# A graph layer whose preamble is put in another order: first rows in two transfers, powers ahead of Pool's other work, step tables last, the turn of the source numbers sooner

## The chip, the core and the metric

The kernel runs on one core of one Trainium2 chip. The metric is the device time of one execution in microseconds. The engines are named as in the profile: PE (TensorE, with PEld for its weight loads), DVE (VectorE), ACT (ScalarE), POOL (GpSimd) and SP (SyncE, here only a queue that issues transfers).

## What is computed

One layer of a graph network over 6250 nodes of 256 features and 100000 edges sorted by destination, in float32. The reference, cut to what matters here:

```
edge_index = jnp.stack([src, dst])
xn = _layernorm(x, axis=-1)
x = x + gnn(xn, W, att_src, att_dst, bias, edge_index) + mix(xn[None], ...)[0]
x = x + ffn(_layernorm(x, axis=-1)[None], ...)[0]
# gnn:
h = (x @ W).reshape(N, HEADS, F_HEAD)
a_src = jnp.einsum('nhf,hf->nh', h, att_src); a_dst = jnp.einsum('nhf,hf->nh', h, att_dst)
e = leaky_relu(a_src[src] + a_dst[dst], 0.2)
alpha = exp(e - e_max[dst]) / denom[dst]
out = segment_sum(alpha[:, :, None] * h[src], dst, num_segments=N)
```

`mix` is a linear attention over all nodes, and `ffn` a mixture of two chosen experts out of eight.

## The kernel before

Everything is written out by hand: five instruction streams (`sp`, `pool`, `act`, `pe`, `dve`), each executed in the order in which it is written, and semaphores between them. The nodes are 49 tiles of 128 rows. Three stages follow one another.

**The preamble**, which the change is about, runs from 0 to about 82 us. SP loads x in lots of tiles (the list `LOADS`). For each lot g, DVE takes mean and variance (`statistics(g)`, L1276 to L1281), POOL raises the variance to the power -1/2 (`deviation(g)`, L584), and DVE subtracts and multiplies (`normalize(g)`, L1287). As DVE and POOL execute in order, DVE has nothing to do while POOL works on the power, unless some other piece is written between `statistics` and `normalize`. PE turns the normalised tiles two by two (`turn(r)`, L963, pair r), ACT copies them out of PSUM (`keep_turned`, L735), PE multiplies them by the weights (`project(i)`, L971, tile i), ACT copies the product out (`h_out`, L743), SP stores it four tiles at a time into the table in HBM (`store_table`, L485), and POOL keeps the 16 scores of each node (`keep(g)`, L615). The ring `ht` has room for 16 tiles, so `h_out(16)` waits for the first store of the table.

The weights for the scores need `headatt`, four short DVE operations (L1328) on the 256 numbers of each of the two attention vectors, which are loaded into `attc`.

Between these stand the pieces that count edges: POOL writes constants (iotas, memsets, semaphore `const`), DVE finds at which step each destination block begins (`last_destinations`, `moved_steps`, `tiles_of_steps`, `tables_of_steps`), PE helps with three sets of small products (`count_blocks` after pair 5, `sum_moved` after pair 9, L981 to L984, and `turn_srcs`, L992, which turns the source numbers of the edges). POOL splits two bias rows into bf16 parts (`in_parts`, L606 to L609), copies the identity beside the scores (`eyes`, L623) and gathers rows of destinations (`row_gathers`, L619).

**The edge loop** (82 to about 1090 us) takes 196 lots of 512 edges in 244 steps. POOL gathers rows of the table for each lot (L668), the first one as soon as the last store of the table has landed. **The dense tail** (to the end) is the experts' work. Neither is touched by the change.

What orders the preamble is thus the written order of each stream. The few lines of the PE stream that set its pace:

```
for r in range(PAIRS + 1):
    project(2 * r)
    ...
    if r + 2 <= PAIRS:
        turn(r + 2)
    if r == 9:
        sum_moved()
    if r == 20:
        turn_srcs()
```

## Time and profile before

| what | us |
|---|---|
| median of 3 runs (1488.17 to 1490.71) | 1488.51 |
| the profiled execution, its own time | 1486.04 |
| its span, first to last instruction | 1483.8 |
| start of the first gather from the table (end of the preamble) | 81.92 |

The profile is of one execution. Its span lies 2.24 us under its own time, and its own time 2.47 us under the median of the runs. Busy shares over the whole span: PE 86%, DVE 65%, POOL 63%, ACT 34%. These mix three stages; for the change only the first 82 us are of interest, and in them who waits for whom.

### The profile page before, as it was taken

Reading aid. Unit: us, or ns where it says so; the run is one execution under the profiler, and the core shown is the slowest. Engines: PE = TensorE matmul, PEld = TensorE weight load, DVE = VectorE, ACT = ScalarE, POOL = GpSimd, SP = SyncE. Lnnn points to the kernel's source line nnn. Section 1 sums busy time; section 2 is a strip of 40 time slices with the busy share of each in tenths; the row PEclk is TensorE's granted clock in tenths of the full one; section 3 lists DMA queues with packets and bytes.
Section 4 is the critical chain, followed back from the end, with each engine's and each line's share of the span. In section 5 each row is a group of like instructions: output and inputs, shape, how many; then the busy total and the mean of one; then the engine's idle time right before and its main releaser. Section 6 shows DMA issues by size and latency. Waiting matters only on the chain.

```text
span 1483.8 us, 26978 instructions
## 1 busy us (share of the span) xinstructions
PE 1271.7 (86%) x5880; PEld 934.2 (63%) x5881; DVE 961.8 (65%) x2596; ACT 500.3 (34%) x1443; POOL 933.6 (63%) x1048
## 2 busy tenths in 40 slices
PE   7957677867888788989889999999867999999997
PEld 5735565655666666767667777777624666766765
DVE  7765556656766667877888888888895342342342
ACT  3633223323333333433334334434356112112111
POOL 4767777777777777777777777777583332232331
PEclk9978989999999999999999999999989999999999
DMA  9955565656566665655666666656402000000000
GB/s 282 311 150 148 148 151 151 154 146 151 157 152 155 151 160 132 165 148 154 161 159 154 161 151 167 156 155 169 106 1 64 14 25 18 18 21 17 18 25 17
DMA packets 128188, 183.41 MB, mean 124 GB/s; under 512 B 29347, under 2 KB 102964, under 8 KB 128116
## 3 DMA queue, kind: packets, MB, share of 16 engines
q0 software_dynamic: 37792, 106.28, 28.1%
q10 hardware_dynamic: 48444, 44.82, 12.5%
q1 hardware_dynamic: 41912, 31.87, 7.0%
q8 instruction: 14, 0.23, 0.1%
q14 instruction: 26, 0.21, 0.0%
HBM read 162.78 MB, written 20.51 MB: 124 GB/s over the span
## 4 chain that ended last, share of the span: by engine, by line
PE 39%; POOL 16%; DMA 15%; issue 14%; DVE 12%; DVEq 2%; SPq 1%; ACT 1%; POOLq 0%; ACTq 0%
POOL work L668 14%; DMA work<-table,idx 14%; PE bank L1240 11%; PE bank L1058 9%; PE joint L1250 6%; PE bank L1250 6%; DVE work L1423 3%; PE bank L1140 2%; PE bank L1112 2%; DVE held L1287 1%; PE joint L1048 1%; DVE work L1559 1%; DVE held L1552 1%; DVE work L1276 1%; DVE work L1402 1%
## 5 line engine op out<-in xcount | busy, mean ns | idle before, releaser
L668 POOL DMA_INDIRECT work<-table,idx x782 | 742.4, 949 | 244.4 <-issue 224.8
L1058 PE MATMUL bank<-work 128*128 128x264 f32 x1952 | 508.9, 406 | 29.5 <-DVE work L1423 29.3
L1058 PEld LDWEIGHTS bank<-work 128*128 128x128 f32 x1952 | 375.9, 198 | 109.0 <-issue 46.9
L1423 DVE TENSOR_TENSOR work<-work,bank 128x1024 f32<-128x1024 f32 x244 | 297.1, 1218 | 17.1 <-ACT bank L787 8.5
L785 ACT ACTIVATE work<-work 128x32 f32<-128x32 f32 x244 | 55.9, 229 | 616.9 <-DVE work L1416 612.4
L1048 PE MATMUL joint<-parts,work 128*128 x976 | 118.8, 246 | 125.7 <-ACT work L779 124.7
L1048 PEld LDWEIGHTS joint<-parts,work 128*128 128x128 bf16 x976 | 73.3, 100 | 208.0 <-issue 197.1
L1240 PE MATMUL bank<-held,work 128*128 (+1 forms) x416 | 170.5, 568 | 0.7 <-DVE work L1629 0.7
L945 ACT ACTIVATE work<-bank,work 128x512 f32<-128x512 f32 (+1 forms) x104 | 68.7, 661 | 267.0 <-PE bank L1240 266.5
L1412 DVE TENSOR_TENSOR work<-work,ads 128x32 f32<-128x32 f32 x244 | 46.9, 192 | 150.6 <-SPq L511 140.4
L715 POOL TENSOR_TENSOR work<-work,half 128x1 f32<-128x1 f32 x49 | 35.3, 721 | 171.1 <-DVE work L1657 167.4
L779 ACT COPY work<-joint 128x512 f32<-128x512 f32 x244 | 138.0, 565 | 9.0 <-DVE ads L1407 9.0
L1430 DVE TENSOR_TENSOR held<-held,bank 128x264 f32 x244 | 103.6, 424 | 53.3 <-PE bank L1058 34.4
L1240 PEld LDWEIGHTS bank<-held,work 128*128 128x128 f32 x416 | 76.5, 190 | 87.6 <-issue 86.9
L1650 DVE TENSOR_TENSOR work<-joint,work 128x256 f32<-128x256 f32 x25 | 10.6, 425 | 160.3 <-PE joint L1250 160.2
L1250 PE MATMUL joint<-work 128*128 128x256 f32 (+1 forms) x400 | 88.8, 378 | 0.0
L1402 DVE TENSOR_SCALAR work<-work,place 128x512 bf16<-128x512 bf16 x244 | 88.1, 361 | 0.0
L1407 DVE TENSOR_REDUCE ads<-joint 128x64 f32<-128x192 f32 x244 | 85.5, 350 | 2.4 <-PE joint L1048 2.4
L709 POOL TENSOR_TENSOR work<-work 128x256 f32<-128x256 f32 x49 | 35.7, 728 | 79.2 <-DVE work L1642 79.2
L1250 PEld LDWEIGHTS joint<-work 128*128 128x128 f32 (+1 forms) x400 | 75.3, 188 | 16.3 <-issue 5.7
L1250 PE MATMUL bank<-work 128*128 128x256 f32 x384 | 85.1, 378 | 0.0
L1250 PEld LDWEIGHTS bank<-work 128*128 128x128 f32 x384 | 72.6, 189 | 10.6
(228 smaller groups left out, 1503.2 us busy)
## 6 DMA issues: line engine op xcount, KB each, us to landing
work<-dst_rows ACTq DMA_DIRECT2D x244, 128.0 KB, 3.5
work<-table,idx POOLq DMA_INDIRECT x782
table<-work SPq DMA_DIRECT2D x12, 528.0 KB, 5.6
xn_d<-held SPq DMA_DIRECT2D x6, 1024.0 KB, 7.8
work<-xn_d ACTq DMA_DIRECT2D x24, 256.0 KB
work<-in_x_dram ACTq DMA_DIRECT2D x24, 256.0 KB
out_dram<-work SPq DMA_DIRECT2D x48, 128.0 KB, 1.7
held<-in_x_dram SPq DMA_DIRECT2D x4, 1024.0 KB, 10.0
```

The costliest lines, as they stand in the source:

```text
L668: pool.indirect_dma_start(out=gath[:, QUAD * j + t, :], out_offset=None, in_=table[:, :], in_offset=bass.IndirectOffsetOnAxis(ap=idx[:, BO ...
L779: act.copy(oh[j % 4], aside[:, :, PART:ASIDE]).then_inc(oh_made, 1)
L785: act.activation(ev, eu[j % 2], ACT.Relu).then_inc(eu_pos, 1)
L945: act.activation(hT[:, k, 0:n], bank[k % 4][:, 0:n], ACT.Gelu, bias=b1s[:, k:k + 1]).then_inc(hid_out, 1)
L1048: last = pe.matmul(aside[:, t, :], oht[j % 2][:, t, :], parts[:, bass.ds(b, ASIDE)], start=True, stop=True)
L1058: last = pe.matmul(bank[SUMS[j % 2]][:, 0:ROW], oh[j % 4][:, t, :], wgt[j % 2][:, t, :], start=(t == 0), stop=(t == QUAD - 1))
L1240: last = pe.matmul(bank[k % 4][:, 0:n], w1s[:, e, c, j * P:j * P + P], xTv[:, c, bass.ds(4 * P * g, n)], start=(c == 0), stop=(c == C - 1))
L1250: last = pe.matmul(bank[4 + t][0:min(P, n - t * P), 0:D], hT[:, k, t * P:min(t * P + P, n)], w2s[:, k, :], start=(k == 0), stop=(k == EJ - 1))
L1402: dve.tensor_scalar(oht[j % 2], dlr[:, QUAD * (j % 4):QUAD * (j % 4) + QUAD, :], place[:], None, ALU.is_equal).then_inc(oht_made, 1)
L1407: dve.tensor_reduce(ads_bank(j), of, AX_X, ALU.add).then_inc(ads_made, 1)
L1423: dve.tensor_mul(w, h, p_bank(j).unsqueeze(3).broadcast_to([P, QUAD, HEADS, FH])).then_inc(weighed, 1)
L1430: dve.tensor_add(sums, sums, bank[SUMS[j % 2]][:, 0:ROW]).then_inc(added, 1)
```

## The change

Eight edits, all in the preamble. The first lot of four tiles becomes two lots of two, so that all later lots have a number one higher. The two attention vectors are loaded from ACT's queue instead of SP's. On DVE, `headatt` stands behind `normalize(0)` instead of ahead of it, and the step tables stand behind the last `normalize` instead of ahead of the 33rd tile's lot. The last two lots' statistics are taken together. On POOL, some iotas change places with powers, the split of the first bias row moves ahead of the power of tiles 24 to 31, the last tile's power moves ahead of the second half of the row gathers, and the `eyes` are made in a row instead of one after each `keep`. On PE, `turn_srcs` stands behind pair 21 instead of pair 20.

```
-LOADS = [(4 * g, 4) for g in range(4)] + [(16 + 8 * g, 8) for g in range(4)] + [(NT - 1, 1)]
+LOADS = [(0, 2), (2, 2)] + [(4 * g, 4) for g in range(1, 4)] + [(16 + 8 * g, 8) for g in range(4)] + [(NT - 1, 1)]
...
@@ pool
             deviation(0)
             link(pool.memset(zeros[:], 0.0))
             link(pool.iota(place[:], ...))
+            deviation(1)
             link(pool.iota(bnum, ...))
             link(pool.iota(bthr, ...))
-            deviation(1)
-            link(pool.iota(step1, ...))
             link(pool.iota(kcol, ...))
             deviation(2)
+            link(pool.iota(step1, ...))
+            deviation(3)
...
-            deviation(5)
             pool.wait_ge(wts, 16 * WEIGHTS)
             in_parts(bks, bk_parts)
+            deviation(6)
             keep(2)
...
             eyes(0, 7)
-            deviation(6)
+            deviation(7)
+            keep(4)
+            keep(5)
             pool.wait_ge(setup_dve, 8)
             pool.wait_ge(padded, 32)
-            keep(4)
             row_gathers(range(0, 4))
-            deviation(7)
-            keep(5)
+            keep(6)
+            deviation(8)
+            deviation(9)
+            keep(7)
             row_gathers(range(4, SC))
-            deviation(8)
-            for g in range(6, QUADS):
+            keep(8)
+            for k in range(1, EYES):
+                eyes(7 * k, 7 * k + 7)
+            for g in range(9, QUADS + 1):
                 keep(g)
-                eyes(7 * (g - 5), 7 * (g - 4))
-            keep(QUADS)
@@ act, ahead of all else (taken from sp)
+                for k, w in enumerate((g_as, g_ad)):
+                    act.dma_start(attc[:, k, :], w.rearrange("(m h) f -> (h f) m", m=C)).then_inc(att_in, 16)
@@ pe
-                if r == 20:
+                if r == 21:
                     turn_srcs()
@@ dve
             statistics(0)
+            normalize(0)
             dve.wait_ge(const, 4)
             dve.wait_ge(att_in, 32)
             (headatt)
-            normalize(0)
-            for g in range(1, 4):
+            for g in range(1, 5):
                 statistics(g)
                 normalize(g)
...
-            normalize(6)
+            normalize(7)
+            statistics(8)
+            statistics(9)
+            normalize(8)
+            normalize(9)
             tables_of_steps()
-            for g in range(7, len(LOADS)):
-                statistics(g)
-                normalize(g)
```

In the listings below, line numbers are those of each kernel; behind the first edits those of the changed kernel are off by a few (L1276 is L1281 there, L1287 is L1292, L584 is L582). `work` is the scratch area with statistics and constants, and `held` holds x and its normalised form.

DVE at the start of the program, before: statistics of four tiles, `headatt` (L1328), four tiles normalised.

```order
L1276 BN_STATS work<-held 128x6 x4
L1279 BN_AGGR work<-work 128x2 x4
L1281 TENSOR_SCALAR work<-work 128x4
L1328 TENSOR_SCALAR work<-kbmask,work 128x8 x4
L1287 TENSOR_SCALAR held<-held,work 128x256 x4
```

And in the changed kernel, the same four tiles:

```order
L1281 BN_STATS work<-held 128x6 x2
L1284 BN_AGGR work<-work 128x2 x2
L1286 TENSOR_SCALAR work<-work 128x2
L1292 TENSOR_SCALAR held<-held,work 128x256 x2
L1334 TENSOR_SCALAR work<-kbmask,work 128x8 x4
L1281 BN_STATS work<-held 128x6 x2
L1284 BN_AGGR work<-work 128x2 x2
L1286 TENSOR_SCALAR work<-work 128x2
L1292 TENSOR_SCALAR held<-held,work 128x256 x2
```

The round of statistics, power and normalisation is now made twice for the four tiles, and `headatt` no longer stands where DVE waits for a power.

POOL around the power of tiles 24 to 31, before (the second power below is that of tiles 24 to 31; `half` holds the exponent):

```order
L584 TENSOR_TENSOR work<-work,half 128x8
L615 COPY aa<-work 128x4x16
L633 CAST work<-work 128x896
L584 TENSOR_TENSOR work<-work,half 128x8
L606 CAST work<-work 65x256
L607 COPY bk_parts<-work 1x256
```

And now:

```order
L582 TENSOR_TENSOR work<-work,half 128x8
L614 COPY aa<-work 128x4x16
L632 CAST work<-work 128x896
L605 CAST work<-work 65x256
L606 COPY bk_parts<-work 1x256
L608 TENSOR_TENSOR work<-work 65x256
L605 CAST work<-work 65x256
L606 COPY bk_parts<-work 1x256
L608 TENSOR_TENSOR work<-work 65x256
L605 CAST work<-work 65x256
L606 COPY bk_parts<-work 1x256
L582 TENSOR_TENSOR work<-work,half 128x8
```

The eight operations that split the first bias row, and the wait for all weights ahead of them, moved to the front of that power.

POOL around the last tile's power (the one on 128x1), before:

```order
L619 DMA work<-dst_pad,work 128x128 x4
L584 TENSOR_TENSOR work<-work,half 128x1
L615 COPY aa<-work 128x4x16
L623 CAST parts<-ident 128x7x128
L615 COPY aa<-work 128x4x16
```

And now:

```order
L582 TENSOR_TENSOR work<-work,half 128x8
L582 TENSOR_TENSOR work<-work,half 128x1
L614 COPY aa<-work 128x4x16
L618 DMA work<-dst_pad,work 128x128 x4
L614 COPY aa<-work 128x4x16
L622 CAST parts<-ident 128x7x128 x6
```

Four gathers and the copies of the identity now stand behind the last power, with no `eyes` right after it.

## Rows read from the trace of the kernel before

**Rows 1.** Chain that ended last, 60 to 83 us: start us, us, what.

```profile
68.60 5.42 DVE held L1287
...
74.06 0.44 PE bank L963 x2
...
77.70 3.39 DMA table<-work
...
81.92 1.04 POOL work L668
```

**Rows 2.** Engines' busy time by stretch: us, PE, PEld, DVE, ACT, POOL, clock, DMA, GB/s.

```profile
42.36:77.30 34.94, 34.07 (x174) 27.50 (x173) 25.76 (x73) 24.81 (x49) 24.36 (x39) 1.00 0.85 283
```

**Rows 3.** PE in order of time: start us, us, instructions, [idle before <- releaser].

```profile
31.74 0.66 PE L963 MATMUL bank<-ident,held 128*128 128x128 f32 x4 [0.53 <-DVE held L1287]
...
39.17 1.06 PE L981 MATMUL joint<-work,ones 48*1 48x256 f32 x2
...
42.37 2.10 PE L971 MATMUL bank<-wg,held 128*128 128x272 f32 x8
...
45.19 1.18 PE L971 MATMUL joint<-wg,held 128*128 128x272 f32 x4 [0.28 <-ACT held L735]
...
61.20 2.00 PE L971 MATMUL bank<-wg,held 128*128 128x272 f32 x8
63.60 0.66 PE L963 MATMUL bank<-ident,held 128*128 128x128 f32 x4 [0.41 <-DVE held L1287]
64.10 1.08 PE L971 MATMUL joint<-wg,held 128*128 128x272 f32 x4
...
66.37 2.00 PE L971 MATMUL bank<-wg,held 128*128 128x272 f32 x8
...
71.92 2.00 PE L971 MATMUL bank<-wg,held 128*128 128x272 f32 x8
...
74.34 1.08 PE L971 MATMUL joint<-wg,held 128*128 128x272 f32 x4
```

**Rows 4.** DVE and POOL in order of time, the first four tiles.

```profile
4.24 1.41 DVE L1276 BATCH_NORM_STATS2 work<-held 128x6 f32<-128x256 f32 x4 [4.12 <-DMA held<-in_x_dram]
5.68 0.38 DVE L1279 BATCH_NORM_AGGREGATE work<-work 128x2 f32<-128x6 f32 x4
...
6.43 1.03 POOL L584 TENSOR_TENSOR work<-work,half 128x4 f32<-128x4 f32 x1 [2.30 <-DVE work L1281]
6.76 0.63 DVE L1328 TENSOR_SCALAR work<-kbmask,work 128x8 f32<-128x8 f32 x4 [0.49 <-DMA work<-in_L_gnn_att_dst_dram]
...
7.50 1.38 DVE L1287 TENSOR_SCALAR held<-held,work 128x256 f32<-128x256 f32 x4
```

**Rows 5.** Busy time by stretch, as in Rows 2, while the first loads arrive.

```profile
2.50:4.20 1.70, 0.00 (x0) 0.00 (x0) 0.00 (x0) 0.00 (x0) 1.47 (x7) 1.00 1.00 350
```

**Rows 6.** DVE and POOL in order of time, lots of eight tiles and the bias split.

```profile
30.27 3.35 DVE L1287 TENSOR_SCALAR held<-held,work 128x256 f32<-128x256 f32 x8 [1.74 <-POOL work L584]
...
38.79 0.59 POOL L606 CAST work<-work 65x256 bf16<-65x256 f32 x1
...
39.27 4.08 DVE L1287 TENSOR_SCALAR held<-held,work 128x256 f32<-128x256 f32 x8 [0.15 <-POOL work L584]
...
43.26 0.23 POOL L615 COPY aa<-work 128x64 f32<-128x64 f32 x1
...
62.81 2.76 DVE L1287 TENSOR_SCALAR held<-held,work 128x256 f32<-128x256 f32 x8 [1.80 <-POOL work L584]
```

**Rows 7.** SP's issue of gamma in order of time.

```profile
29.41 0.36 SPq L471 DMA_DIRECT2D gam<-in_L_ffn_gamma_dram  x1
```

**Rows 8.** DMA issues, 0 to 82 us: count, KB each, median us to landing.

```profile
gam<-in_L_ffn_gamma_dram SPq DMA_DIRECT2D x1, 128.0 KB, 4.8
```

**Rows 9.** Who waited for whom, 0 to 82 us: us in total, times, longest.

```profile
DVE held L1287 <- POOL work L584: 13.0, 8, 3.4
...
ACT work L743 <- DMA table<-work: 5.8, 1, 5.8
```

More of the change, by code:

```diff
@@ L438, in _ @@
             sp.dma_start(wg[:, :, 0:D], gW.rearrange("(c p) f -> p c f", p=P)).then_inc(wg_in, 16)
-            with nc.allow_non_contiguous_dma(reason="256 numbers"):
-                for k, w in enumerate((g_as, g_ad)):
-                    sp.dma_start(attc[:, k, :], w.rearrange("(m h) f -> (h f) m", m=C)).then_inc(att_in, 16)
             load_x(1)
             load_x(2)
+            load_x(3)
             with nc.allow_non_contiguous_dma(reason="the last destination of each lot of edges"):
                 sp.dma_start(ld_i, dst[0:WHOLE * QUAD * P].rearrange("(t e) -> e t", e=QUAD * P)[QUAD * P - 1:QUAD * P, :]).then_inc(ld, 16)
-            load_x(3)
             load_x(4)
+            load_x(5)
             def pad(k, a, b, done):
@@ L458, in _ @@
             sp.dma_start(srcs_i[rows:rows + 1, SRC - 1, 0:EDGES % P], src[EDGES // P * P:EDGES].rearrange("(p e) -> p e", p=1)).then_inc(srcs_in, 16)
-            for g in range(5, len(LOADS)):
+            for g in range(6, len(LOADS)):
                 load_x(g)
@@ L588, in _ @@
             link(pool.iota(place[:], [[0, 1]], base=0, channel_multiplier=1, allow_small_or_imprecise_dtypes=True))
+            deviation(1)
             link(pool.iota(bnum, [[0, 1]], base=1, channel_multiplier=1, allow_small_or_imprecise_dtypes=True))
             link(pool.iota(bthr, [[0, 1]], base=P, channel_multiplier=P, allow_small_or_imprecise_dtypes=True))
-            deviation(1)
-            link(pool.iota(step1, [[1, KW], [0, QUAD]], base=0, channel_multiplier=0, allow_small_or_imprecise_dtypes=True))
             link(pool.iota(kcol, [[P, SC]], base=0, channel_multiplier=1, allow_small_or_imprecise_dtypes=True))
             deviation(2)
+            link(pool.iota(step1, [[1, KW], [0, QUAD]], base=0, channel_multiplier=0, allow_small_or_imprecise_dtypes=True))
+            deviation(3)
             link(pool.iota(iota_f[:], [[1, P]], base=0, channel_multiplier=0, allow_small_or_imprecise_dtypes=True))
@@ L623, in eyes @@
                 pool.tensor_copy(partv[:, a:b, PART:ASIDE], ident[:].unsqueeze(1).broadcast_to([P, b - a, P])).then_inc(eyes_made, 1)
-            deviation(3)
+            deviation(4)
             keep(0)
@@ L629, in _ @@
             link(pool.memset(bsum_parts[:], 0.0))
-            deviation(4)
+            deviation(5)
             keep(1)
@@ L751, in zero @@
                              zeros[:, 0:(NT * ROW - (NT - 1) * D) // 3].unsqueeze(1).broadcast_to([P, 3, (NT * ROW - (NT - 1) * D) // 3])).then_inc(zeroed, 1)
+            with nc.allow_non_contiguous_dma(reason="256 numbers"):
+                for k, w in enumerate((g_as, g_ad)):
+                    act.dma_start(attc[:, k, :], w.rearrange("(m h) f -> (h f) m", m=C)).then_inc(att_in, 16)
             act.wait_ge(wg_turned, 1)
@@ L1329, in _ @@
             last.then_inc(headatt_made, 1)
-            normalize(0)
-            for g in range(1, 4):
+            for g in range(1, 5):
                 statistics(g)
                 normalize(g)
-            statistics(4)
+            statistics(5)
             last_destinations()
-            normalize(4)
-            statistics(5)
-            moved_steps()
             normalize(5)
             statistics(6)
+            moved_steps()
+            normalize(6)
+            statistics(7)
             tiles_of_steps()
-            normalize(6)
+            normalize(7)
[3 more added lines that the diff above has]
+            normalize(9)
             tables_of_steps()
-            for g in range(7, len(LOADS)):
-                statistics(g)
-                normalize(g)
             dve.wait_ge(srcs_turned, 1)
```

## The prediction

> **What bounds the kernel now.** I read the page first, then the chain of work that ended last inside the first 82 us, then PE in order of time, because a chain names one path and not how much slack the next one has.
>
> The chain looks like an invitation. It goes through DVE's last normalisation, a single tile that stands there for 5.42 us, then through PE's last turn at 74.06, the last store of the table (77.70, landing 3.39 us later) and the first gather at 81.92 [rows 1]. The list of waits agrees: DVE's normalisations waited 13.0 us in eight times for POOL's powers, the longest 3.4 us [rows 9]. Read alone, that says the preamble is bound by DVE and POOL.
>
> PE says otherwise. From 42.36 to 77.30 it is busy 34.07 of 34.94 us [rows 2]. One pair of tiles costs PE 2.27 us when nothing holds it (64.10 to 66.37), and its work is given: at 42.37 it takes up pair 10 of 24, and fourteen pairs at 2.27 plus the last single tile and the turn of the source numbers fill the stretch [rows 3]. Above the stated cadence I find three excesses: 42.37 to 45.19 is 2.82, so 0.55 over; 61.20 to 64.10 is 2.90, so 0.63 over, of which 0.41 is shown as a wait for DVE; and 71.92 to 74.34 is 2.42 where the single last tile needs only half a turn of 0.66, so up to 0.45 over (2.42 - 2.27 + 0.3), and at the least 0.14 (74.06 less the end at 73.92) [rows 1, 3]. So everything DVE and POOL could give back after 42 us is worth 1.6 us at most. Before that, PE did follow DVE: its turn of tile 16 at 31.74 had waited for DVE's normalisation of tiles 16 to 23 that began at 30.27, and from 31.74 to 39.17 and through `sum_moved` to 42.37 PE goes on without a gap in these rows [rows 3, 6]. The preamble is therefore "DVE until tile 16, then PE". Any delay of DVE ahead of tile 16 moves PE's whole remaining work; any gain of DVE behind it is nearly all idle time.
>
> **The front, which gets longer.** Before, DVE had all four first tiles normalised at 7.50 + 1.38 = 8.88 [rows 4]. In the changed kernel:
> - The first transfer is 256 KB instead of 512. The stretch 2.50 to 4.20 moves 350 GB/s [rows 5], so half the bytes are 0.75 us, and DVE starts at 4.24 - 0.75 = 3.5. Bound: 4.24 if the halved transfer lands no sooner.
> - From landing to the start of the power took 6.43 - 4.24 = 2.19. Two tiles fewer take off half of 1.41 and half of 0.38, leaving 1.29. The power of four tiles took 1.03 [rows 4]; for two I have no row, between half (0.52) and all of it; I take 0.75. With 0.04 to hand over and half of 1.38 for the normalisation, a round is 1.29 + 0.79 + 0.69 = 2.77.
> - Two rounds are 5.54. `headatt` (0.63) was made while POOL worked on the power (6.76, inside 6.43 to 7.46) [rows 4]; it now stands between the rounds with nothing beside it and costs its 0.63 in full.
> - 3.5 + 5.54 + 0.63 = 9.7, against 8.88: DVE is 0.8 us later at tile 4. Bounds: +0.3 (powers at 0.52) to +2.1 (transfer no earlier, powers at 1.03).
>
> From tile 4 to tile 16 the two orders are alike where it matters: the long iota of the step numbers still follows the power of tiles 4 to 7, so it collides with the same normalisation as before. SP gains the issue of two short transfers and gets one more, nothing that DVE waits for.
>
> **Tiles 16 to 31.** The split of the first bias row now stands ahead of the power of tiles 24 to 31. It took 38.79 to 43.26, 4.47 us [rows 6], and starts when the weights are in. Gamma, issued behind them on the same queue at 29.41, landed 4.8 us later, so they are in by 34.2 [rows 7, 8]. POOL is then done by 38.7 and the power is at most some 0.7 us late; PE wants tile 24 only after pair 10, two us after 42.37, and DVE began these tiles at 39.27, so about 3 us of slack cover it. If the weights came later than 37 the cover would be gone, and each us more would cost one. What does cost is the overlap: eight tiles beside this sort of POOL work took 4.08, and 2.76 beside gathers [rows 6], 1.32 more, a third of the overlap. Here about 1 us of tiles 16 to 23 (shifted by 0.8, ending at 34.4) lies beside the split: +0.3 on DVE, which passes through the moved steps to `sum_moved`. Bounds 0 and 1.3.
>
> At this spot a page speaks against the change. The Trainium skill ("SBUF — State Buffer", Who interferes with whom) says that DVE in a two-port mode and GpSimd take a shared port pair in turn and that the loser blocks for the whole instruction. The trace shows both faces: the third of above, and one tile that sat 5.42 us beside five copies of the identity [rows 1]. By the row the overlap costs 0.3; by the page's rule it would cost the full 1.0 to 1.3. I leave that as a rival.
>
> **The back, which gives something back.** The excess of 0.55 at 42.37 stems from ACT, which waited 5.8 us for the first store of the table [rows 9] and not for PE; when PE comes 1.1 us later ACT has caught up, so the 0.55 is absorbed. The 0.63 at 63.60 goes away if tiles 40 to 47 are normalised only 0.41 us sooner: the step tables no longer stand ahead of their statistics, and 4.47 us of the split no longer stand in front of the power before, where DVE's longest wait of 3.4 us was. The 0.45 at 74 goes away if the last tile is normalised before 73.9: its power no longer stands behind four gathers and no `eyes` follow it, so it should come about ten us sooner. The step tables and the later `turn_srcs` then fall into idle time of DVE; on PE the latter is the same work one pair later. The tail (last product to store to first gather, 77.3 to 81.92) is unchanged.
>
> **Sum.** +0.8 +0.3 -0.55 -0.63 -0.45 = -0.5 us at the first gather (81.4). The edge loop starts from there whole, so the span is 1483.3 and the profiled execution 1485.5. That execution was 2.5 us under the median of the runs; on the median it is **1488.0**. Worst ends of the terms: 0.3 - 1.63 = -1.3, and 2.1 + 1.3 - 0.55 - 0.41 - 0.14 = +2.3.
>
> **Rivals.**
> - *The chain is right (faster).* The 5.42 us tile shrinks to 0.35, the powers come sooner, and PE could follow. For it: rows 1 and 9. Against it: PE's cadence. It needs PE's pair to be shorter than 2.27 when its inputs are early. It would give 5.1 + 0.6 - 0.8, about -5: **1483.6**.
> - *The 256 numbers come late (slower).* DVE now waits for both attention vectors in between its first two rounds, in order, and everything to tile 16 is queued behind. They are fetched as 4-byte pieces from ACT's queue beside x. Before, they held DVE until 6.7 [rows 4]; now they are wanted at 3.5 + 2.77 = 6.3. Landing as before costs 0.4 and decides nothing; from 9.8 on the kernel is slower by over 3 us. At a landing of 11: 4.7 - 0.5, **1492.7**. The Trainium skill ("DMA: Bandwidth & Descriptors", Issuing engines are not separate DMA queues) says that transfers of all issuers interleave on the same 16 DMA engines, so a queue of their own does not put them ahead of x; the trace's stretch at full rate agrees that they would share.
> - *Full blocking (no measurable change).* Overlap at 1.3 instead of 0.3: **1489.0**.
>
> **Chances.** The forecast 0.76, the chain 0.10, late numbers 0.07, full blocking 0.07. About 0.2% (3 us) is what a measurement of this kernel can tell from no change; so faster 0.10, same 0.83, slower 0.07. The likeliest case's own range is 1486.7 to 1490.8 by the terms. Below it the range goes on towards the chain's case and takes in that the runs themselves lay 2.5 us apart: **1485.0 to 1490.8**.
>
> **What the changed profile would show.** DVE's first tile-4 statistics at about 9.7; PE's turn of tile 16 near 32.5 and pair 10 near 43.4; from there no wait on DVE, 2.27 us a pair; DVE's last normalisation near 61 with 0.35 us for the tile; the first gather at 81 to 82. I am wrong if PE's turn of tile 16 comes at or before 31.7, if PE shows gaps behind 46, or if the loop, though unchanged, takes a different time than from 81.92 to the end before.

## The result, and the profile after

The changed kernel takes 1491.34 us (median of 22 runs, 1487.77 to 1495.69), the kernel before beside it 1488.80 us (22 runs, 1487.34 to 1491.19). The ratio is 1.0017, 95% interval 1.0009 to 1.0024: slower by 2.5 us, between 1.3 and 3.6. The prediction was 1488.0 us and "no measurable change"; the time lies 0.5 us above its range. Beside e9 to e11 two executions ran at a lower granted clock (1666.79 us at 0.743 and 1579.35 us at 0.832, where the others have 0.95 to 0.97), and these two are in no ratio.

The title says that the turn of the source numbers comes sooner. It is the other way round: `turn_srcs` stands one pair later (behind pair 21), and PE makes it at 71.80 instead of 68.64 us.

DVE at the start of the program, in order of time (start us, us, what):

```profile
4.14 0.76 DVE L1281 BATCH_NORM_STATS2 work<-held 128x6 f32<-128x256 f32 x2 [4.01 <-DMA held<-in_x_dram]
...
6.29 0.73 DVE L1292 TENSOR_SCALAR held<-held,work 128x256 f32<-128x256 f32 x2 [0.91 <-POOL work L582]
6.95 0.62 DVE L1334 TENSOR_SCALAR work<-kbmask,work 128x8 f32<-128x8 f32 x4
7.48 0.74 DVE L1281 BATCH_NORM_STATS2 work<-held 128x6 f32<-128x256 f32 x2
...
9.60 0.73 DVE L1292 TENSOR_SCALAR held<-held,work 128x256 f32<-128x256 f32 x2 [0.89 <-POOL work L582]
10.25 1.40 DVE L1281 BATCH_NORM_STATS2 work<-held 128x6 f32<-128x256 f32 x4
```

Half of the bytes arrived hardly sooner than all of them had (DVE starts on them at 4.14 against 4.24 [rows 4]), and the statistics of tile 4 start at 10.25, where they started at 8.79 before. A power of two tiles took POOL 0.72 us:

```profile
5.54 0.72 POOL L582 TENSOR_TENSOR work<-work,half 128x2 f32<-128x2 f32 x1 [1.41 <-DVE work L1286]
```

DVE from tile 16 on. The rows that answer to it are 30.27, 39.27 and the last normalisation at 68.60 [rows 1, 6]:

```profile
31.72 3.96 DVE L1292 TENSOR_SCALAR held<-held,work 128x256 f32<-128x256 f32 x8 [1.74 <-POOL work L582]
...
41.33 4.49 DVE L1292 TENSOR_SCALAR held<-held,work 128x256 f32<-128x256 f32 x8 [0.15 <-POOL work L582]
...
59.17 3.27 DVE L1292 TENSOR_SCALAR held<-held,work 128x256 f32<-128x256 f32 x9 [1.06 <-POOL work L582]
```

PE in order of time, against [rows 3]:

```profile
33.19 0.66 PE L968 MATMUL bank<-ident,held 128*128 128x128 f32 x4 [0.53 <-DVE held L1292]
...
41.23 1.06 PE L986 MATMUL joint<-work,ones 48*1 48x256 f32 x2 [0.57 <-DVE work L1307]
...
44.43 2.10 PE L976 MATMUL bank<-wg,held 128*128 128x272 f32 x8
46.36 0.60 PE L968 MATMUL bank<-ident,held 128*128 128x128 f32 x4
46.80 1.08 PE L976 MATMUL joint<-wg,held 128*128 128x272 f32 x4
```

PE is 1.45 us late at the turn of tile 16, 2.06 at `sum_moved` and at pair 10, 1.61 at pair 11. The last product of the preamble ends at 77.78, where it ended at 77.25: 0.53 us late. PE no longer stops on the way, as the stretch shows (columns as in [rows 2]):

```profile
41.20:77.80 36.60, 36.55 (x193) 29.77 (x193) 23.76 (x78) 25.18 (x48) 24.18 (x38) 1.00 0.88 287
```

And who waited for whom in the first 82 us, against [rows 9]: the wait for powers fell from 13.0 to 9.6 us and its longest piece from 3.4 to 1.7. ACT's longest wait for a store of the table fell from 5.8 to 3.2.

```profile
DVE held L1292 <- POOL work L582: 9.6, 9, 1.7
...
ACT work L745 <- DMA table<-work: 3.7, 2, 3.2
```

The first gather:

```profile
81.56 0.97 POOL L670 DMA_INDIRECT work<-table,idx  x1 [3.10 <-DMA table<-work]
```

It comes 0.36 us sooner than before [rows 1]. So this one execution has the first gather where the forecast put it (81.4), but by luck: PE's last product ends 0.53 us later than before, where the forecast wanted it 0.5 sooner, and the stretch from there to the gather, which was to stay as it was, took 3.78 us instead of 4.67. Inside it, the last store of the table landed 2.52 us after its issue instead of 3.39 [rows 1]:

```profile
78.23 2.52 DMA table<-work
```

The span is 1488.0 where the other's was 1483.8. The 4.1 us stand in stages that the change doesn't touch: the edge loop from first gather to last add took 994.6 us against 993.2, and from the experts' first product to the end 348.9 against 345.9. The second one has a visible cause. Busy time by stretch around the experts' start, changed kernel:

```profile
1136.00:1144.00 8.00, 6.10 (x14) 3.09 (x15) 0.16 (x1) 2.91 (x7) 0.00 (x0) 0.64 0.87 263
```

and the kernel before:

```profile
1136.00:1144.00 8.00, 7.29 (x22) 3.64 (x23) 0.16 (x1) 3.21 (x6) 0.00 (x0) 1.00 0.81 235
```

The column after POOL is TensorE's granted clock: 0.64 against 1.00. In the changed kernel it lay at 0.5 (1.2 GHz of 2.4) for 6.8 us from 1138.3, after PE had waited for ACT and DVE between short products. Whether that belongs to the change or to the one execution could not be read from two profiles, so the experiments begin there.

### The profile page after: what moved, and what is told of

It reads as the page before. It is cut to its first block, busy times and chain, and to the rows that moved or that the text cites. A ratio compares the mean times of both kernels' runs of the same rounds, so it can differ in the third digit from the quotient of the medians.

```text
span 1488.0 us, 26982 instructions
## 1 busy us (share of the span) xinstructions
PE 1269.7 (85%) x5880; PEld 931.9 (63%) x5881; DVE 958.5 (64%) x2597; ACT 500.8 (34%) x1443; POOL 932.9 (63%) x1049
## 4 chain that ended last, share of the span: by engine, by line
PE 41%; POOL 17%; issue 15%; DMA 12%; DVE 12%; DVEq 1%; ACT 1%; SPq 0%; POOLq 0%; ACTq 0%
POOL work L670 16%; DMA work<-table,idx 12%; PE bank L1245 11%; PE bank L1063 10%; PE joint L1255 6%; PE bank L1255 6%; DVE work L1429 3%; PE bank L1145 2%; PE bank L1117 2%; PE bank L976 1%; PE joint L1053 1%; DVE work L1565 1%; DVE held L1558 1%; DVE work L1481 1%; DVE held L1292 1%
## 5 line engine op out<-in xcount | busy, mean ns | idle before, releaser
L1245 PE MATMUL bank<-held,work 128*128 (+1 forms) x416 | 173.5, 576 | 0.9 <-DVE work L1635 0.9
L711 POOL TENSOR_TENSOR work<-work 128x256 f32<-128x256 f32 x49 | 35.7, 729 | 78.9 <-DVE work L1648 78.9
```

What stands on the lines that cost most here:

```text
L1245: last = pe.matmul(bank[k % 4][:, 0:n], w1s[:, e, c, j * P:j * P + P], xTv[:, c, bass.ds(4 * P * g, n)], start=(c == 0), stop=(c == C - 1))
```

## The experiments

Each ratio below is to the kernel before, timed beside that run. The sets (e1 to e4, e5 to e8, e9 to e11, e12) were timed apart, so across sets ratios are compared and not medians. The table gives instants of each profile in us: PE's turn of tile 16, pair 11's first product, the end of the preamble's last product, the first gather, the last add of the edge loop, the experts' first product and the span.

| kernel | tile 16 | pair 11 | product ends | gather | last add | experts | span |
|---|---|---|---|---|---|---|---|
| before | 31.74 | 45.19 | 77.25 | 81.92 | 1075.1 | 1137.9 | 1483.8 |
| changed | 33.19 | 46.80 | 77.78 | 81.56 | 1076.2 | 1139.1 | 1488.0 |
| e1 changed again | 34.31 | 48.94 | 79.91 | 85.88 | 1078.8 | 1141.7 | 1487.6 |
| e2 before again | 31.90 | 47.89 | 79.17 | 83.05 | 1077.0 | 1140.3 | 1487.9 |
| e3 front undone | 31.72 | 46.74 | 77.72 | 81.53 | 1074.1 | 1136.9 | 1482.8 |
| e4 front alone | 33.28 | 47.96 | 78.93 | 84.07 | 1080.3 | 1144.4 | 1490.3 |
| e5 vectors on SP | 32.93 | 48.49 | 79.62 | 85.34 | 1077.9 | 1142.2 | 1488.1 |
| e6 queue alone | 32.96 | 47.10 | 78.83 | 84.70 | 1084.7 | 1149.0 | 1494.9 |
| e7 tail filled | 31.69 | 46.39 | 77.37 | 81.20 | 1074.9 | 1138.3 | 1484.2 |
| e8 sum in two | 31.64 | 46.69 | 77.77 | 83.67 | 1076.3 | 1139.7 | 1487.3 |
| e9 DVE ahead | 29.22 | 45.47 | 76.45 | 81.41 | 1076.7 | 1140.1 | 1486.0 |
| e10 and early store | 29.99 | 45.45 | 77.20 | 82.88 | 1076.4 | 1140.5 | 1486.4 |
| e11 before, filled | 31.65 | 46.27 | 77.25 | 82.35 | 1076.9 | 1140.3 | 1486.2 |
| e12 store alone | 31.64 | 47.35 | 78.92 | 82.76 | 1079.7 | 1143.0 | 1491.2 |

**e1 and e2: both kernels once more, unedited.** How much of the difference is the execution?

> The changed kernel once more, for a second record of where TensorE's granted clock falls. Theory A (the loss is work: the front of the preamble costs PE some time and the rest of the program hands it on) expects this profile to lie within 1 us of the first one at every stage: tail start near 1139, span near 1488. Theory B (the loss is where the clock happens to fall) expects the first gather at 81.5 within 0.3 us again, but a span that differs by one or two times 1.5 to 3.5 us from 1488, with the difference in stretches of half clock at other places (the fall at 1138 to 1145 absent or elsewhere). Timed against before: +1.3 to +3.6 us under both.

> The kernel before, unchanged, as a null. Its ratio to itself must be 1 within the interval. Theory A expects a profile like the first (span 1483.8 within 1 us). Theory B expects the span to move by some us with the places of half clock, as for the changed kernel.

Measured: e1 1492.27 us, ratio 1.0015 (1.0001 to 1.0030); e2 1489.42 us, ratio 0.9995 (0.9979 to 1.0010). The loss repeats over many runs, but single profiles scatter by more: the same kernel has spans of 1483.8 and 1487.9, and the changed kernel has its first gather at 81.56 and at 85.88. Neither theory had expected that: e1's span is that of the first profile within 0.4 us, but its first gather comes 4.3 us later and its last add and its experts 2.6. The fall of the clock at the experts does not follow the change: e1 has none between 1096 and 1485 us, and e2 has two (1130 to 1134 and 1140 to 1145). e1's late turn of tile 16 is the clock too, for DVE began that tile only 0.2 us later than in the first profile (31.92 against 31.72). The clock lay at its lower level from about 31.1 to 34.5 us:

```profile
30.76 3.76 PE L976 MATMUL bank<-wg,held 128*128 128x272 f32 x8
```

In the first profile these eight products took 2.10. In the preamble, PE of e2 in order of time, and its stretch:

```profile
40.65 2.67 PE L984 MATMUL bank<-ones,work 48*128 48x1 f32 x16
43.25 4.00 PE L971 MATMUL bank<-wg,held 128*128 128x272 f32 x8
47.04 1.06 PE L963 MATMUL bank<-ident,held 128*128 128x128 f32 x4
47.89 1.38 PE L971 MATMUL joint<-wg,held 128*128 128x272 f32 x4
```

```profile
41.70:48.50 6.80, 6.80 (x22) 5.63 (x23) 6.26 (x25) 3.91 (x7) 5.98 (x14) 0.50 1.08 368
```

The same stretch of the first profile of the same program:

```profile
41.70:48.50 6.80, 6.52 (x36) 5.38 (x36) 6.08 (x25) 5.86 (x12) 5.92 (x13) 1.00 1.08 366
```

The clock fell while PE made the one-column products of `sum_moved`; the eight products of pair 10 took 4.00 us instead of 2.10 [rows 3], and pair 11 started 2.7 us later. Of the fourteen profiles of the table, eleven show such a fall between 40 and 49 us; only the first profiles of the two kernels and e8 have the clock at 1.00 there. In e2, e10 and e12 it lasts 6.8 us, in the other eight 3.4, and e1 and e5 have another one at 31 to 35 us. From pair 11 to the end of the last product every profile but one takes 30.97 to 31.75 us; the kernel before in its first profile took 32.06. The 1.1 us that the prediction wanted back (0.63 + 0.45) are in that one execution alone. Elsewhere PE already comes late to pair 11, and from there the stretch is within 0.8 us of what it is in the changed kernel, also in e2, e4, e11 and e12, which lack the back of the change.

**e3: the front undone, the back kept** (first lot of four, vectors on SP, `headatt` ahead of `normalize(0)`).

```
-LOADS = [(0, 2), (2, 2)] + [(4 * g, 4) for g in range(1, 4)] + ...
+LOADS = [(4 * g, 4) for g in range(4)] + ...
```

> The changed kernel with its front undone: first four tiles in one transfer, the attention vectors on SP's queue, their DVE work ahead of the first normalisation; all else as changed. DVE then begins the statistics of tile 4 at 8.8 again instead of 10.25, PE's turn of tile 16 comes at 31.8 instead of 33.2, its last product of the preamble 1.5 to 2 us sooner than in the changed kernel (75.8 to 76.3 instead of 77.8). Theory A: 1.5 to 2 us below the changed kernel, so within +-1 us of before or up to 1 below. Theory B: the median falls by less than that or by more, as the clock has it; no relation to the 1.5 to 2 us.

Measured: 1490.70 us, ratio 1.0001 (0.9990 to 1.0012). PE's turn of tile 16 is back at 31.72, and the loss is gone within the interval. The last product, expected at 75.8 to 76.3, ends at 77.72: pair 10 ran at the lower clock (3.77 us instead of 2.10). The whole back of the change (powers ahead, tables last, `turn_srcs` one pair later) is worth nothing that this shows, though the 0.5 us of the forecast would be too little to see in this interval.

**e4: the front alone, on the kernel before.**

```
-LOADS = [(4 * g, 4) for g in range(4)] + ...
+LOADS = [(0, 2), (2, 2)] + [(4 * g, 4) for g in range(1, 4)] + ...
...
+                    act.dma_start(attc[:, k, :], ...).then_inc(att_in, 16)
...
+            normalize(0)
             dve.wait_ge(const, 4)
```

> The kernel before with the front alone: two transfers of two tiles, attention vectors on ACT's queue, their DVE work between the two rounds. Tile 4 at 10.3 on DVE, PE's turn of tile 16 at 33.2, and none of the stalls behind given back. Theory A: PE ends the preamble 1.2 to 2 us later than before, so +1 to +2.5 us. Theory B: the same shift in the preamble, but a median that need not follow it.

Measured: 1492.83 us, ratio 1.0014 (1.0003 to 1.0026), the loss of the whole change. Its DVE is that of the changed kernel to 0.1 us (the view ends at 11 us, inside the second row):

```profile
9.68 0.74 DVE L1289 TENSOR_SCALAR held<-held,work 128x256 f32<-128x256 f32 x2 [0.89 <-POOL work L582]
10.33 1.07 DVE L1278 BATCH_NORM_STATS2 work<-held 128x6 f32<-128x256 f32 x3
```

The intervals of e3 and e4 overlap (up to 1.0012 and from 1.0003), so it is the two together with the trace (tile 16 at 31.72 and 33.28) that put the loss in the front. How the delay travels is seen best where the clock fell for the same time. With one fall of 3.4 us, the last product ends at 77.72, 77.37 and 77.25 with the old front (e3, e7, e11) and at 78.93 and 78.83 with a late one (e4, e6): 1.4 us apart, as are their turns of tile 16 (31.7 against 33.28 and 32.96). So where the slack is taken, the delay goes nearly whole to the end of PE's work.

**e5: the changed kernel with the vectors on SP's queue, behind the weights of the layer. e6: the kernel of e3 with only the vectors moved to ACT's queue.** These ask why the halved transfer came at 4.14 and not at 3.5.

```
-                    act.dma_start(attc[:, k, :], ...).then_inc(att_in, 16)
+                    sp.dma_start(attc[:, k, :], ...).then_inc(att_in, 16)
```

> The changed kernel with the attention vectors back on SP's queue behind the weights (and ahead of the second transfer of x). If the 4-byte pieces on ACT's queue are what kept the halved first transfer from landing sooner (4.14 instead of the 3.5 that I forecast, against 4.24 whole), DVE starts here at 3.5 and waits for the vectors behind its first normalisation, until about 6.6; tile 4 at 9.8 to 10.1 instead of 10.25. Rival: the transfer's time is its start-up and not its bytes; then DVE starts at 4.1 here too. Time: within 0.5 us of the changed kernel under both, since the second round and the exposed vectors' work remain.

> The kernel with the front undone (first four tiles in one transfer, vectors' work under the first power), but with the vectors loaded from ACT's queue. It tells the queue from the split. Theory: the queue alone costs DVE at most what the first transfer lands later (0 to 0.7 us), and the split with its second round the rest: tile 4 at 8.8 to 9.5, PE's turn of tile 16 at 31.8 to 32.4. Rival: the queue is the whole loss; then turn 16 at 33.2.

Measured: e5 1490.95 us, ratio 1.0008 (0.9999 to 1.0017); e6 1491.12 us, ratio 1.0009 (0.9996 to 1.0021). The first statistics of e5, and of e6:

```profile
3.49 0.76 DVE L1281 BATCH_NORM_STATS2 work<-held 128x6 f32<-128x256 f32 x2 [3.36 <-DMA held<-in_x_dram]
...
9.99 1.40 DVE L1281 BATCH_NORM_STATS2 work<-held 128x6 f32<-128x256 f32 x4
```

```profile
5.45 1.41 DVE L1279 BATCH_NORM_STATS2 work<-held 128x6 f32<-128x256 f32 x4 [5.32 <-DMA held<-in_x_dram]
...
10.01 1.40 DVE L1279 BATCH_NORM_STATS2 work<-held 128x6 f32<-128x256 f32 x4
```

DVE starts on the 256 KB at 3.49 when they are alone, as forecast; beside the vectors at 4.14. It starts on the 512 KB alone at 4.24 [rows 4], beside them at 5.45. The last column of the stretch while x arrives says why, in GB/s: changed, then e5, then e6, against 350 in [rows 5].

```profile
2.50:4.20 1.70, 0.00 (x0) 0.00 (x0) 0.06 (x1) 0.56 (x1) 1.47 (x7) 1.00 0.74 194
```

```profile
2.50:3.50 1.00, 0.00 (x0) 0.00 (x0) 0.01 (x1) 0.00 (x0) 0.85 (x6) 1.00 1.08 378
```

```profile
2.50:5.40 2.90, 0.00 (x0) 0.00 (x0) 0.00 (x0) 0.61 (x1) 1.49 (x7) 1.00 0.79 200
```

But e5 also shows that the sooner start gives little: the second pair's statistics begin at 7.21 and tile 4 at 9.99, 0.26 us before the changed kernel. From landing to tile 4 it takes 6.50 us, where one round of four tiles took 4.55 (4.24 to 8.79). It is 0.39 more than the 6.11 of the changed kernel: DVE pauses for 0.1 us before `headatt` (6.48) and before the second pair's statistics (7.21), where the changed kernel starts the next operation 0.1 us before the last one ends. The view names no releaser for pauses so short. For e6 the expectation failed at tile 4 (8.8 to 9.5, measured 10.01) and at tile 16 (31.8 to 32.4, measured 32.96). So the split with its second round makes tile 4 late by 1.20 us, the queue alone by 1.22, and both together by 1.46: the vectors on ACT's queue cost 1.22 us beside the whole transfer and 0.26 beside the split one. On the clock of the whole kernel, neither e5 nor e6 is distinguishable from e1 or from before.

**e7: the kernel of e3 with PE's idle time ahead of the experts filled.** The added turns of the identity go to a bank that nothing reads.

```
+            def fill(n):
+                for _ in range(n):
+                    pe.transpose(bank[1][:, 0:P], ident[:], ident[:])
...
+                    if g >= EARLY - 1:
+                        fill(2)
...
+            fill(4)
             pe.wait_ge(route_dve, ROUTE - 1)
...
+            fill(4)
             pe.wait_ge(route_dve, ROUTE)
```

> The kernel with the front undone, and 4x4 to some 40 idle turns of the identity on TensorE between the last turns of y and the experts' first product, into a bank that nothing reads. Nothing in the results changes. Theory B (the granted clock fell at 1130 to 1145 in three of six profiles, once costing the experts' start 3.1 us, because TensorE has pauses there): no fall between 1095 and 1480 here, 1 to 1.5 us off the median and the slowest executions gone. Rival: the fall has nothing to do with the pauses, or the turns delay the chain of y by as much: no gain, or up to +1 us.

Measured: 1487.26 us, ratio 0.9990 (0.9971 to 1.0010). Its profile has no fall at the experts, and first product to end is 345.9 us; but e3 had none either. The ratio is 0.0011 under that of e3 (1.6 us), on intervals that overlap: pointing the expected way, not shown. The slowest executions, expected to go, did not: one of the twelve took 1501.95 us.

**e8: the kernel of e3 with the sixteen one-column products of `sum_moved` one pair later**, so that a pair of full-sized products stands between the two halves of the block. It asks whether the clock then falls less often.

```
+            def columns_moved():
                 for c in range(SC):
...
+                if r == 10:
+                    columns_moved()
```

> The kernel with the front undone, and the block of small products behind pair 9 in two: the rows behind pair 9, the eight columns behind pair 10. Theory: the granted clock fell in four of five profiles near 42 us because this block (3.2 us with one column or 48 rows at a time) keeps TensorE nearly idle; each fall costs the PE-bound rest of the preamble 1 to 2.7 us. In two halves with a pair between them the fall should be rarer: product of tile 22 at 45.2 to 46 instead of 46.7 to 47.9, 1 to 2 us off the median. Rival: the fall is set by the total over a longer stretch and comes anyway: no gain.

Measured: 1490.67 us, ratio 1.0005 (0.9992 to 1.0018). The clock stays at 1.00 from 41.7 to 48.5 us in its profile, but so it does in two profiles with the block whole, and pair 11, expected at 45.2 to 46, starts at 46.69. PE in order of time:

```profile
42.35 2.10 PE L974 MATMUL bank<-wg,held 128*128 128x272 f32 x8 [1.87 <-ACT held L738]
44.29 0.60 PE L966 MATMUL bank<-ident,held 128*128 128x128 f32 x4
44.82 1.94 PE L989 MATMUL bank<-ones,work 48*128 48x1 f32 x16
46.69 1.18 PE L974 MATMUL joint<-wg,held 128*128 128x272 f32 x4
```

The block came out from under a wait: pair 10 still starts at 42.35, now after a wait of 1.87 us, and pair 11 at 46.69. So here the time of pair 10 is set by ACT, which waits for the first store, and `sum_moved` had filled that wait. No gain, and a fact that the prediction lacked: a DVE that is sooner brings pair 10 forward only as far as the first store comes forward with it (0.96 us in e9).

**e9: the kernel of e7 with DVE's statistics one lot ahead** (`statistics(g + 1)` before `normalize(g)`), **and e10: e9 with the first two stores of the table issued among the loads.** They ask whether the bound is what it was said to be: DVE until tile 16, then PE, with the table's store between. Two more edits are not in the lines below: on POOL the split of the first bias row stands behind the power of tiles 24 to 31 again, and in e10 (and e12) ACT clears the accumulators one round later.

```
             normalize(0)
+            statistics(1)
+            statistics(2)
+            normalize(1)
+            statistics(3)
+            normalize(2)
             statistics(4)
+            normalize(3)
...
+            store_table(0)
             for t, w in ((wks[:], wk), (wqs[:], wq), (wvs[:], wv), (wos[:], wo), (wrs[:], Wr)):
                 sp.dma_start(t, ...)
+            store_table(1)
```

> Front undone and tail filled, and on DVE the statistics of a lot taken ahead of the normalisation of the one before, so that no power is waited for up to tile 16; on POOL the split of the first bias row back behind the power of tiles 24 to 31. DVE then normalises tile 16 at 25 to 26 instead of 30.3. Theory (the preamble is DVE until tile 16, then PE): PE's turn of tile 16 at 26 to 27. But ACT still waits for the first store of the table, which landed at 41, so PE's product of tile 20 stays at 42.3 to 42.7 and the gain is caught there: within 0.5 us of the kernel with the tail filled alone (0.999 of before). Rival: the store is not what holds tile 20; then its product comes near 37 and the preamble ends 3 to 5 us sooner.

> The same with the first two stores of the table issued ahead of and among the weights' loads instead of behind them and behind the first store of the normalised rows, and the clearing of the accumulators on ACT one round of pairs later. Now nothing holds tile 20: its product at 36.5 to 38.5, last product of the preamble near 74 (PE has 61 us of work from its first product at 11.6 and some at the low clock), first gather at 78 to 80, so 3 us less than the kernel with the tail filled alone: 0.996 to 0.998 of before. Rival: another wait takes over (keeps on POOL, zeroing on ACT behind the store of the rows), and it stays at 0.999.

Measured: e9 1488.11 us, ratio 0.9993 (0.9981 to 1.0005); e10 1485.74 us, ratio 0.9976 (0.9963 to 0.9989), 3.4 us under the kernel before and so, by the ratios, under the changed kernel too. PE and ACT of e9:

```profile
29.22 0.60 PE L966 MATMUL bank<-ident,held 128*128 128x128 f32 x4
...
36.57 1.06 PE L984 MATMUL joint<-work,ones 48*1 48x256 f32 x2
...
41.41 0.96 PE L974 MATMUL bank<-wg,held 128*128 128x272 f32 x2 [1.58 <-ACT held L738]
```

```profile
ACT work L746 <- DMA table<-work: 7.8, 2, 7.5
```

And ACT of e10:

```profile
ACT work L750 <- DMA table<-work: 0.5, 1, 0.5
```

Tile 16 is turned 2.5 us sooner than before in e9 and without a wait for DVE, but not at 26 to 27 as expected, for now PE is the bound ahead of tile 16 as well. PE from its first products to that turn:

```profile
11.60:29.20 17.60, 17.60 (x84) 14.11 (x83) 16.93 (x60) 9.11 (x20) 9.36 (x17) 1.00 1.08 331
```

In the kernel before, PE waited for DVE for 2.2 us on this way, and a DVE that is further ahead can give little more. Pair 10 comes only 0.96 us sooner, as ACT waits 7.5 us for the store. In e10 that wait is gone and `sum_moved` runs at 37.34. Its own profile lost this again (clock at 0.5 from 40.2 to 47.0, pair 10's products 4.00 us) and is no faster than e9's. Every instant that was expected of it is missed: pair 10 at 40.81 (36.5 to 38.5), the last product's end at 77.20 (74), the first gather at 82.88 (78 to 80). Only the ratio is as expected. So the gain stands on the nine timed runs, and where it comes in isn't seen in a trace.

**e11: the kernel before with only the fillers of e7.**

> The kernel before with only the idle turns of the identity in the pauses between the last turns of y and the experts' first product. Theory: from the last step's sum to the end takes 409.3 us in each execution instead of 408.7 to 411.8; 0.5 to 1 us off the median, no fall of the clock between 1095 and 1480. Rival: no gain or a loss of 0.6 us, the price of the turns.

Measured: 1487.76 us, ratio 0.9993 (0.9981 to 1.0005). The same direction and size as e7, again not told from nothing. Of the four profiles with fillers (e7, e9, e10, e11), three have no fall of the clock between 1095 and 1480 us; e10 has two (1098 to 1102 and 1129 to 1133), against the theory. Of the ten without fillers, seven have one or two between 1100 and 1480. The preamble of e11 carries a fall from 42.0 to 45.4, pair 11 comes 1.08 us later than in the first profile, and the last product ends at 77.25 all the same.

**e12: the kernel before with only the early stores.**

> The kernel before, with the first two stores of the table issued right behind the x loads and the five large weight loads, and ACT's zeros one round later; no other edit. In the kernel before, ACT's copy of tile 16 waits for the first store 5.8 us, and PE's pair 10 for ACT 0.55 us (0.28 of it shown). Theory A (PE is the bound from tile 16 on, and this stall is real only where the granted clock stays at its upper level): ACT's wait for the table falls to under 1 us, pair 10 to pair 11 takes 2.3 us if no fall of the clock lies there, PE's last product of the preamble ends at 76.7 in an undisturbed execution, and the time is 0 to 0.8 us less: ratio 0.9995 to 1.0000. Theory B (the stores, sooner, also bring the last stores and the first gather forward, and that is what the fastest kernel gained over the one with DVE ahead alone): ratio 0.998 to 0.999, with the first gather before 80.5. Theory C (a store among the loads delays the weights and the bias split, and DVE with them): turn of tile 16 unchanged at 31.7, sum_moved later than 39.5, ratio above 1.0005.

Measured: 1489.07 us, ratio 1.0002 (0.9987 to 1.0016). ACT's wait for the table is gone from its list, `sum_moved` stands at 39.07, and the first gather at 82.76. The early stores alone gain nothing (theory A, within the interval), delay nothing (against theory C) and bring no gather forward (against theory B). The last product, which theory A put at 76.7 without a fall of the clock, ends at 78.93 with one of 6.8 us, so this profile doesn't test that part. What e10 gains over e9 it gains only together with the DVE that is ahead, or it is partly chance: their intervals overlap.

## Why the prediction was wrong

**The bound was right.** "DVE until tile 16, then PE" holds in every profile where DVE isn't put ahead; in e9 it is PE from the start, and in e3, e8 and e9 pair 10 also waits for ACT. The rival that believed the chain is refuted: the last normalisation ends at 62.4 instead of 74.0, and PE's last product ends no sooner for it (77.78 against 77.25, e3 77.72).

Three terms of the sum were mis-sized: the front, the overlap, and above all the give-back.

**The front**, "+0.8 us at tile 4", measured +1.46 (10.25 against 8.79), inside its bounds of +0.3 to +2.1 but nearly twice the value taken. Of the error of 0.7, 0.6 is the first term, and 0.1 that the forecast counted from 8.88, the end of the normalisation, where the statistics of tile 4 start at 8.79. As to the first term: the transfer was costed at 3.5, as if it had the DMA engines for itself, and landed at 4.1. The vectors' 4-byte pieces, moved to another queue, shared them: 194 GB/s instead of 350. e5 and e6 show it from both sides. The Trainium skill ("DMA: Bandwidth & Descriptors", Issuing engines are not separate DMA queues) says that transfers of all issuers interleave on the same 16 DMA engines; the traces agree. I had weighed this for what x does to the vectors, and not for what the vectors do to x, though the bound "4.24 if the halved transfer lands no sooner" stood in the text. The rounds were nearly right: from landing to tile 4 6.11 us against 5.54 + 0.63 = 6.17.

**The overlap term was half of what it is**: +0.3 forecast, 0.61 measured (3.96 against 3.35 us for tiles 16 to 23, [rows 6]), and it passed whole to `sum_moved`, where 1.45 became 2.06. e4, which leaves the split where it was, has 3.35 for these tiles. The forecast took a third of the overlap, an average over a lot, and about 1 us of it, though its own instants (the split from 34.2, the tiles until 34.4) gave less; measured are some 1.8 us (33.9 to 35.7). Read tile by tile, no third is paid. Two of these tiles, each with the POOL operation beside it:

```profile
34.42 0.39 POOL L606 COPY bk_parts<-work 1x256 bf16<-1x256 bf16 x1
34.42 0.54 DVE L1292 TENSOR_SCALAR held<-held,work 128x256 f32<-128x256 f32 x1
...
34.88 0.80 DVE L1292 TENSOR_SCALAR held<-held,work 128x256 f32<-128x256 f32 x1
34.89 0.64 POOL L608 TENSOR_TENSOR work<-work 65x256 f32<-65x256 f32 x1
```

Each tile ends 0.15 us after POOL's operation ends, whether that took 0.39 or 0.64, where a tile by itself takes 0.40. The Trainium skill ("SBUF — State Buffer", Who interferes with whom) would make it a block for the whole instruction, and instruction by instruction the trace agrees: 34.42 + 0.39 and 34.89 + 0.64 are followed by ends at 34.96 and 35.68. What was wrong is the price that the forecast gave to a block (1.3 us): one tile passes with each POOL operation, and three tiles of this lot are held (0.48, 0.54 and 0.80 us instead of 0.40), which makes the 0.6.

**The give-back is the largest part of the miss. It was right in the profile it was read from and wrong as a forecast of the median.** In the two first profiles it is nearly as said: 2.06 late at pair 10, 0.53 late at the end, so 1.53 of the 1.63. But it is slack, and slack is spent once. In all twelve other profiles PE reaches pair 11 later than 45.19 (45.45 to 48.94 in the table), in eleven of them with a fall of the clock between 40 and 49 us, and e11 shows the old order absorbing 1.1 us of it without a loss at its end. A front that is 2.06 us late finds that slack taken. That the timed executions carry the fall as often as the profiles do is an inference that no trace shows. I read three excesses of one execution as a property of the program. The profile's own time, 2.5 us under the median, was the sign that it was not a typical one, and I used that distance as a constant instead.

**Sum.** Five profiles with the late front (changed, e1, e4, e5, e6) have their first gather at 84.3 us on average, the seven with the old front (before, e2, e3, e7, e8, e11, e12) at 82.4: 2.0 us, near the 2.06 at `sum_moved` and the 2.2 us that a ratio of 1.0015 is. The forecast of -0.5 is off by these missing parts: about 1.0 us of the front and overlap, and about 1.5 us of slack. That the average fits so well is partly luck. It is of few profiles with a spread of 4.3 and 2.5 us within the sets, and only 1.1 of it stands at the end of the last product (79.0 against 77.9). The other 0.9 stands between there and the first gather (5.3 against 4.4), a stretch that takes 3.8 to 3.9 or 4.7 to 6.0 us in both sets.

The traces show what this stretch goes with. ACT issues loads of destination rows (`dst_rows`) at nearly the instant at which SP issues the last store. In e1 they come first, and the store issued at 80.36 takes 4.70 us to land:

```profile
80.14 0.35 ACTq L776 DMA_DIRECT2D work<-dst_rows  x1
...
80.36 4.70 DMA table<-work
```

In the first profile of the changed kernel the store comes first (78.23, 2.52 us to land, above):

```profile
78.72 1.92 ACTq L776 DMA_DIRECT2D work<-dst_rows  x4
```

Over the profiles: where the first of these loads is issued 0.4 to 0.5 us after the store (changed, e2, e3, e7, e12), the store lands in 2.5 to 2.6 us; at 0.2 to 0.3 us after it (e4, e11) in 3.8 to 3.9; at the same time or before it (e1, e5, e6, e8, e9, e10) in 3.7 to 4.7. The kernel before in its first profile lies outside this (1.36 us after, 3.39). That the loads hold up the store is argued from this order and not tested. Why the front should shift it, and so whether these 0.9 us belong to the change, stays open.

**"The tail is unchanged"** was one of the signs to watch, and so was the loop. Both moved in the profiles (loop 992.6 to 1000.0 us; experts 345.9 without a fall of the clock in them, up to 348.9 with one) without following the change, so most of the 4.1 us between the first two spans says nothing about it. Late vectors, the other rival, did not occur: DVE found them in at 6.95 without a wait. Full blocking occurred instruction by instruction, at 0.6 us and not at the 1.3 that this rival put on it.

## What to carry to other kernels

Before a stall is counted as gain, look at whether it is there in a second execution: a short stall of the bounding engine is slack that absorbs whatever delay comes first, and a change ahead of it can't have it back as well. Cost a transfer moved to an idle queue by what it does to the large transfer beside it, too: here two vectors of 256 numbers of 4 bytes cost the first rows 0.6 to 1.2 us. Splitting the first lot doubles the round trip between two engines, and pays only if something else stands in between; issuing the next lot's statistics ahead of the normalisation (e9) removes the wait without a second round, though e9 by itself isn't shown to be faster. Before a share of an overlap is carried from one lot to another, look at single instructions: here three were held to the end of their neighbour on POOL.

## What the hardware did that was not expected

- 2 x 256 pieces of 4 bytes beside x brought the rate from 350 to 378 GB/s down to about 200, for 512 KB as for 256.
- TensorE's granted clock fell to its lower level in, or up to 2 us after, a block of sixteen one-column products in eleven of fourteen profiles, with PE busy without a gap (6.80 of 6.80 us in e2), and not at the same instant from one execution to the next. With the old front and DVE's order as before (e2, e3, e7, e11, e12) it makes pair 11 1.1 to 2.7 us later than in the first profile. That the block is the cause is not shown: it is there without a fall in two profiles.
- The normalisation of a tile beside one of POOL's operations for the bias split ends 0.15 us after that operation. POOL leaves 0.06 to 0.08 us between one and the next, and one tile passes with each, so eight take up to 4.49 us (4.62 in e3), where 2.70 is the time of eight beside nothing of the kind:

```profile
51.16 2.70 DVE L1292 TENSOR_SCALAR held<-held,work 128x256 f32<-128x256 f32 x8 [1.25 <-POOL work L582]
```

- Beside copies between which POOL leaves no pause, nothing passed: the single last tile of the kernel before [rows 1] sat through five copies of the identity and the short copies between them, and ended at 74.0, again 0.15 us after the last of them (72.93 + 0.92). POOL in order of time, the first and the last of these:

```profile
68.70 0.92 POOL L623 CAST parts<-ident 128x896 bf16<-128x896 f32 x1
69.58 0.23 POOL L615 COPY aa<-work 128x64 f32<-128x64 f32 x1
69.75 0.92 POOL L623 CAST parts<-ident 128x896 bf16<-128x896 f32 x1
...
72.93 0.92 POOL L623 CAST parts<-ident 128x896 bf16<-128x896 f32 x1
```
